# A state space layer whose convolution and skip move to TensorE and whose gate moves to VectorE

**Profiler page.** The page is one execution under the profiler, slowest core; times in us unless marked ns, Lnnn a source line. Parts: engine busy times, 40 slices in busy tenths (PEclk is TensorE's granted clock), DMA queues, the critical chain, the costliest instruction groups (busy, mean ns, idle before and its releaser), DMA issues. The chain is left out here.

```text
span 7596.0 us, 187108 instructions
## 1 busy us (share of the span) xinstructions
PE 6585.3 (87%) x69426; PEld 3590.0 (47%) x69426; DVE 5980.2 (79%) x8356; ACT 4137.5 (54%) x4543; POOL 3718.7 (49%) x1987
## 2 busy tenths in 40 slices
PE   4777776777777898999999999999999996999999
PEld 1322222222322343666666666666666662444444
DVE  6999999999998338888888888888888884444444
ACT  3454554554454444667666666666676662433333
POOL 2555555555555004767677677767676770000000
PEclk8888888888888897999999999999999997999999
DMA  2222122122221451010101000010101012121211
GB/s 88 73 67 73 64 76 70 64 76 69 67 73 61 146 166 49 10 39 9 38 10 31 15 19 28 17 31 9 38 10 37 10 33 96 50 75 50 74 52 64
DMA packets 186994, 404.43 MB, mean 53 GB/s; under 512 B 29827, under 2 KB 101855, under 8 KB 183530
## 3 DMA queue, kind: packets, MB, share of 16 engines
q1 hardware_dynamic: 186090, 392.56, 16.0%
HBM read 314.24 MB, written 78.21 MB: 52 GB/s over the span
## 5 line engine op out<-in xcount | busy, mean ns | idle before, releaser
L1235 DVE TENSOR_REDUCE at_mx<-at_ps_m 128x1 f32<-128x512 f32 x4184 | 2784.5, 691 | 521.1 <-PE at_ps_m L1326 437.9
L1225 ACT ACTIVATE at_ex<-at_ps_s,score_scale 128x1024 f32<-128x1024 f32 x2048 | 2278.0, 1115 | 1123.4 <-PE at_ps_s L1352 835.5
L1198 POOL TENSOR_TENSOR at_es<-at_ex 128x1024 f32<-128x1024 f32 x960 | 2281.3, 2378 | 935.6 <-ACT at_ex L1225 933.7
L1326 PE MATMUL at_ps_m<-at_k_max,at_q 96*32 96x512 f16 x16736 | 1840.8, 386 | 48.1 <-issue 20.8
L664 PE MATMUL l_psy<-l_st,l_ident 128*128 128x512 f32 x2064 | 1198.3, 735 | 638.7 <-POOL l_st L590 586.3
L590 POOL TENSOR_TENSOR l_st<-l_st,l_bcb 128x1024 f32<-128x1024 f32 x512 | 1203.4, 2350 | 1025.8 <-DVE l_last L482 705.5
L1352 PE MATMUL at_ps_s<-at_q,at_k_main 99*32 99x512 f16 x16392 | 1368.2, 380 | 24.0 <-issue 24.0
L1368 PE MATMUL at_ps_o<-at_ex,at_v 128*32 128x256 f32 x16384 | 1338.2, 380 | 13.5 <-issue 13.1
L504 DVE TENSOR_TENSOR_SCAN l_st<-l_dec,l_last,l_psd 128x512 f32<-128x512 f32 x1024 | 1249.2, 1259 | 0.5
L664 PEld LDWEIGHTS l_psy<-l_st,l_ident 128*128 128x128 f32 x2064 | 469.4, 237 | 1353.4 <-POOL l_st L590 732.8
L375 ACT ACTIVATE l_dec<-l_dt,l_neg_a 128x512 f32<-128x512 f32 x1024 | 652.3, 711 | 349.5 <-DVE l_st L504 349.1
(11 more groups left out here) (222 smaller groups left out, 4911.6 us busy)
## 6 DMA issues: line engine op xcount, KB each, us to landing
l_bcb<-bc_rows SPq DMA_DIRECT2D x259, 512.0 KB, 3.7
ex_gb<-gates SPq DMA_DIRECT2D x17, 2048.0 KB, 7.1
at_v<-v_rows SPq DMA_DIRECT2D x36, 512.0 KB, 4.6
v_rows<-qkv_vt SPq DMA_DIRECT2D x64, 256.0 KB, 2.9
at_k_max<-k_parts SPq DMA_DIRECT2D x108, 128.0 KB, 2.7
at_k_main<-k_parts SPq DMA_DIRECT2D x108, 128.0 KB, 2.7
at_q<-q_parts SPq DMA_DIRECT2D x198, 64.0 KB, 2.0
l_xb<-in_x SPq DMA_DIRECT2D x18, 512.0 KB, 6.1
```

Of the source, the lines that this page charges most:

```text
L1198: g.tensor_tensor(es[:, i % ES], ex[:, e], ex[:, e + 1], ALU.add).then_inc(es_ready, 1)
L1225: nc.scalar.activation(ex[:, k % EX], ps_s[:, k % 2], ACT.Exp, scale=scale_col).then_inc(ex_ready, 1)
L1235: v.tensor_reduce(mx[:, par, u // (2 * QT), u % (2 * QT):u % (2 * QT) + 1], ps_m[:, slot % BANKS], AX.X, ALU.max)\
L1326: ins = t.matmul(ps_m[rows, slot % BANKS], q_st[c % QB][0:3 * HD, s, q * P + rows.start:q * P + rows.stop], k_max[:, s, kc * T:(kc + 1) * ...
```

**Old kernel.**

| | before |
|---|---|
| time, median of 3 | 7,597.26 us (7,596.69 to 7,600.76) |
| the profiled execution, time / span | 7,597.79 / 7,596.0 us |
| whole span: TensorE, VectorE, ScalarE, GpSimd busy | 87%, 79%, 54%, 49% |
| 800 to 1,200 us: TensorE, VectorE, ScalarE, GpSimd busy | 287.2, 398.2, 202.3, 236.1 us of 400 |
| the same stretch: granted TensorE clock | 0.86 |
| VectorE's last scan of the layer ends | about 2,433 us |
| the layer's last residual ends | about 2,468 us |

**Computes.**

```python
# group norm, then layer norm, come before
xz = xs @ W_in
xin, z = jnp.split(xz, 2, axis=-1)
xc = silu(depthwise_causal_conv(xin, conv_w, 4 taps) + conv_b)
dbl = xc @ W_x
dt = jax.nn.softplus(dbl[..., :16] @ W_dt + b_dt)
Bm, Cm = dbl[..., 16:32], dbl[..., 32:]
def step(h, inp):
    dA = jnp.exp(dt_t[:, :, None] * A)
    h = dA * h + dt_t[:, :, None] * b_t[:, None, :] * x_t[:, :, None]
    y = jnp.einsum('bdn,bn->bd', h, c_t)
    return (h, y)
y = ys + xc * D_skip
y = y * silu(z)
x = x + y @ W_out
```

**Patch.** The four taps of the convolution become products on TensorE with diagonal matrices, built once at the start, and ScalarE copies the results and adds the bias. The skip term becomes the first product of the sum over states. The gate moves from GpSimd to VectorE and reads the sum from PSUM. The copies of the B, C and dt rows move from VectorE to ScalarE. The input products that make z come later, in two parts; the dt chain is one index earlier; the output product is at index 2 instead of 8, and residual at 4 instead of 10. ScalarE loads one table set that holds both exp and ln ahead of their use. In the attention layer a constant is renamed, with no other effect.

```diff
+    tap_diag = sb("tap_diag", [P, MT, TAPS, P])
+    skip_diag = sb("skip_diag", [P, MT, P])
...
-    XZ_PRODUCT = (4, 5, 6, 7)
-    XZ_COPY = (5, 6, 7, 8)
+    XZ_PRODUCT = (4, 5, 8, 13)
+    XZ_COPY = (5, 6, 9, 14)
...
-                    if n == 11:
+                    if n == 6:
                         sp.wait_ge(x1_ready, KT * (c + 1))
                         sp.dma_start(chunk_view(x1, c), xr[:]).then_inc(x1_stored, 16)
+                    if n == 11:
                         load_x(c + 2, (c + 2) % NCH)
...
-            def conv_tap0(cn):
-                act.wait_ge(xz_copied, 2 * MT * cn + MT)
-                act.wait_ge(dt_ready, cn)
-                for m in range(MT):
-                    s.activation(cv[:, m], xi[:, m, 0:T], ACT.Identity, scale=taps[:, m, 0:1],
-                                 bias=conv_b[:, m:m + 1]).then_inc(conv_first, 1)
-
-            def silus(cn, jn):
+            def copy_conv(cn, m):
+                act.wait_ge(conv_ready, MT * cn + m + 1)
+                if m == 0:
+                    act.wait_ge(dt_ready, cn)
+                s.activation(cv[:, m], psp[:, m % 2], ACT.Identity, bias=conv_b[:, m:m + 1]).then_inc(conv_copied, 1)
+
+            def silu_conv(cn, jn):
+                act.wait_ge(conv_copied, MT * (cn + 1))
+                act.wait_ge(out_ready, KT * cn)
+                s.activation(xc[jn][:], cv[:], ACT.Silu).then_inc(xc_ready, 1)
+                s.preload_act_table_set("natural_log_exp_and_others")
+
+            def silu_z(cn, jn):
                 act.wait_ge(xz_copied, 2 * MT * (cn + 1))
                 s.activation(sz[jn][:], sz[jn][:], ACT.Silu).then_inc(sz_ready, 1)
-                act.wait_ge(conv_ready, MT * (cn + 1))
-                act.wait_ge(out_ready, KT * cn)
-                s.activation(xc[jn][:], cv[:], ACT.Silu).then_inc(xc_ready, 1)
+                s.preload_act_table_set("natural_log_exp_and_others")
+
+            def keep_rows(cn):
+                G = 2 * NS
+                act.wait_ge(bc_ready, cn + 1)
+                act.wait_ge(bc_stored, 16 * cn)
+                s.activation(bcs[:], psp[0:G, 0], ACT.Copy).then_inc(bc_kept, 1)
+                s.activation(dlow[:], psp[G:G + DTR, 0], ACT.Copy).then_inc(dlow_copied, 1)
...
+            s.preload_act_table_set("natural_log_exp_and_others")
...
+                if n == 9:
+                    silu_conv(cn, jn)
+                if n == 14:
+                    log_part(cn)
                 if n in XZ_COPY:
                     copy_xz(cn, jn, 2 * XZ_COPY.index(n))
                     copy_xz(cn, jn, 2 * XZ_COPY.index(n) + 1)
-                if n == 6:
-                    conv_tap0(cn)
-                if n == 9:
-                    silus(cn, jn)
-                if n == 13:
-                    norm_group(cn + 1)
+                if n in (7, 8):
+                    copy_conv(cn, 2 * n - 14)
+                    copy_conv(cn, 2 * n - 13)
+                if n == 11:
+                    keep_rows(cn)
+                if n == 12:
                     copy_u(cn, jn, 0)
                     copy_u(cn, jn, 1)
-                if n == 14:
+                    norm_group(cn + 1)
+                if n == 13:
                     copy_u(cn, jn, 2)
                     copy_u(cn, jn, 3)
                     exp_part(cn)
                 if n == 15:
-                    log_part(cn)
+                    silu_z(cn, jn)
                     square(cn + 1)
...
-            def conv(cn, ms):
-                for k in range(1, TAPS):
-                    for m in ms:
-                        if k == 1:
-                            dve.wait_ge(conv_first, MT * cn + m + 1)
-                        else:
-                            dve.wait_ge(conv_part, (TAPS - 2) * MT * cn + (TAPS - 2) * ms[0] + len(ms) * (k - 2) + (m - ms[0]) + 1)
-                        v.scalar_tensor_tensor(out=cv[:, m], in0=xi[:, m, k:k + T], scalar=taps[:, m, k:k + 1],
-                                               in1=cv[:, m], op0=ALU.mult, op1=ALU.add)\
-                            .then_inc(conv_ready if k == TAPS - 1 else conv_part, 1)
-
-            def keep_rows(cn):
-                G = 2 * NS
-                dve.wait_ge(bc_ready, cn + 1)
-                dve.wait_ge(bc_stored, 16 * cn)
-                v.tensor_copy(bcs[:], psp[0:G, 0]).then_inc(bc_kept, 1)
-                v.tensor_copy(dlow[:], psp[G:G + DTR, 0]).then_inc(dlow_copied, 1)
             def dt_and_dtx(cn, jn):
...
-            def skip(c, jp):
+            def gate(c, jp):
                 dve.wait_ge(slot_free, NS * c + SLOTS)
-                for m in range(MT):
-                    v.scalar_tensor_tensor(out=xc[jp][:, m], in0=xc[jp][:, m], scalar=d_skip[:, m:m + 1],
-                                           in1=psy[:, m], op0=ALU.mult, op1=ALU.add).then_inc(y_skip, 1)
+                dve.wait_ge(sz_ready, c)
+                v.tensor_tensor(xc[jp][:], psy[:], sz[jp][:], ALU.mult).then_inc(y_gated, 1)
...
+            for m in range(MT):
+                for k in range(TAPS):
+                    v.tensor_scalar(tap_diag[:, m, k], ident[:], taps[:, m, k:k + 1], None, ALU.mult).then_inc(diag_ready, 1)
+                v.tensor_scalar(skip_diag[:, m], ident[:], d_skip[:, m:m + 1], None, ALU.mult).then_inc(diag_ready, 1)
...
-                if n == 7:
-                    conv(cn, (0, 1))
-                if n == 8:
-                    conv(cn, (2, 3))
-                if n == 11:
-                    keep_rows(cn)
-                if n == 15:
+                if n == 14:
                     dt_and_dtx(cn, jn)
...
-                        skip(c, 1 - j)
-                    if n == 10:
+                        gate(c, 1 - j)
+                    if n == 4:
                         residual(c)
...
-            def gate(c, jp):
-                pool.wait_ge(y_skip, MT * (c + 1))
-                pool.wait_ge(sz_ready, c)
-                g.tensor_tensor(xc[jp][:], xc[jp][:], sz[jp][:], ALU.mult).then_inc(y_gated, 1)
...
-                    if n == 5:
-                        gate(c, 1 - j)
...
-                pe.wait_ge(u_copied, MT * cn)
+                pe.wait_ge(xz_copied, 2 * MT * cn)
...
+                    pe.wait_ge(x1_ready, KT * cn)
                 elif m == 1:
                     pe.wait_ge(ln_ready, cn + 1)
+                elif m == MT or m == MT + 1:
+                    pe.wait_ge(conv_copied, MT * cn + m - 1)
+                elif m >= MT + 2:
+                    pe.wait_ge(u_copied, MT * cn + m - MT + 1)
...
+            def conv_product(cn, m):
+                if m < 2:
+                    pe.wait_ge(xz_copied, 2 * MT * cn + m + 3)
+                else:
+                    pe.wait_ge(conv_copied, MT * cn + m - 1)
+                for k in range(TAPS):
+                    ins = t.matmul(psp[:, m % 2], tap_diag[:, m, k], xi[:, m, k:k + T], start=(k == 0), stop=(k == TAPS - 1))
+                ins.then_inc(conv_ready, 1)
+
             def x_products(cn, jn):
                 pe.wait_ge(xc_ready, cn + 1)
-                pe.wait_ge(xz_copied, 2 * MT * (cn + 1))
-                pe.wait_ge(x1_ready, KT * cn)
...
-                elif m >= 2:
+                elif m == 1:
+                    pe.wait_ge(xz_copied, 2 * MT * cn + MT + 2)
+                else:
                     pe.wait_ge(u_copied, MT * cn + m - 1)
...
-                if at_end:
-                    pe.wait_ge(d_ready, KT * (c + 2))
-                else:
-                    pe.wait_ge(xz_copied, 2 * MT * (c + 2))
+                pe.wait_ge(d_ready, KT * (c + 2))
+                if not at_end:
+                    pe.wait_ge(ln_ready, c + 2)
...
-            def sum_states(c, i):
+            def sum_states(c, i, j):
                 n = (i - LAG) % NS
+                if n == 0:
+                    pe.wait_ge(y_gated, c + 1)
+                    pe.wait_ge(xc_ready, c + 1)
+                    for m in range(MT):
+                        t.matmul(psy[:, m], skip_diag[:, m], xc[j][:, m], start=True, stop=False, skip_group_check=True)
                 pe.wait_ge(hc_ready, 2 * (NS * c + i + 1))
-                if n == 0:
-                    pe.wait_ge(y_skip, MT * (c + 1))
                 for m in range(MT):
-                    ins = t.matmul(psy[:, m], ident[:], st[:, n % SLOTS, m], start=(n == 0), stop=(n == NS - 1),
+                    ins = t.matmul(psy[:, m], ident[:], st[:, n % SLOTS, m], start=False, stop=(n == NS - 1),
...
-                if n == 10:
+                if n in (6, 7):
+                    conv_product(cn, 2 * n - 12)
+                    conv_product(cn, 2 * n - 11)
+                if n == 9:
                     x_products(cn, jn)
-                if n == 12:
+                if n == 11:
                     dt_product(cn, 0)
                     dt_product(cn, 1)
-                if n == 13:
+                if n == 12:
                     dt_product(cn, 2)
                     dt_product(cn, 3)
...
```

(41 more changed lines are left out.)

**After the run.** The kernel now needs 3.8% less time.

The kernel after takes 7,308.2 us (7,304.56 to 7,310.41) against 7,597.0 us (medians of four): a ratio of 0.9618, with a 95% interval of 0.9606 to 0.963. That is 289 us less.

What follows compares the result with a forecast made beforehand. The prediction took VectorE to bound the state space layer: gains of 128, 21, 7 and 68 us sum to 224, less 10 for waits, some 4 lost at the start, about 5 gained at the end; 7,383 us, from 7,350 to 7,435.

Steps and rivals of the forecast that it cites:

- Convolution off VectorE: State space layer: 12 multiply-adds of some 0.67 us in each of 16 chunks leave VectorE, 128 us gained.
- GpSimd's gate blocks VectorE's drive products: State space layer: beside GpSimd's gate two drive products take 5.63 us instead of 1.41; moving it gains 68 us.
- Row copies 21 us and skip into gate 7 us: State space layer, VectorE: two row copies leave, 1.3 us a chunk; skip (2.7 us) becomes a gate of about 2.3 us.
- Waits for TensorE: State space layer: TensorE runs late around some indices, residual may wait up to 2 us; 10 us taken off the gain.
- The layer's ends: State space layer: start loses some 4 us to the diagonal matrices, end gains about 5 us without GpSimd's gate.
- ScalarE's table loads are off the path: Claim made about the state space layer, where ScalarE is half busy: its table loads do not set the time; no gain counted.
- The change acts in the state space layer: Claim that the change acts in the first 2,470 us, where VectorE sets the time; nothing was forecast for later layers.
- The forecast's rival: State space layer: TensorE's clock stays at half, 204 us a chunk against 144, kernel about 8,500 us; any slower outcome had 0.03.

**Why the prediction was wrong.**

The forecast was 7,383 us, between 7,350 and 7,435; the kernel took 7,308.2 us instead of 7,597.0. Of the 289 us, the forecast had 215, all in the state space layer. That layer gave 230 us. The other 58 us came from later layers, where the forecast had nothing, and 52 of them from the attention input layer, which lies between the state space layer and attention.

**Main cause of the gain, and right:** VectorE's own work set the state space layer's time, and 13 to 14 us of it in a chunk went away. From the first to the last scan the kernel took 2,301.3 us before and 2,080.9 us after, 220.4 us less, with VectorE busy 398 of 400 us in both. The forecast had 224 us there, less 10 for waits. Its terms, one by one:

- *Convolution off VectorE, 128 us.* With the convolution alone put back into the kernel after, this stretch was 125.3 us longer and the kernel took 7,429.9 us instead of 7,308.2. Right.
- *GpSimd's gate blocks VectorE's drive products, 68 us.* With the gate alone moved to VectorE in the kernel before, the drive products' busy time fell from 778.1 to 708.0 us, 70 us, and the kernel took 7,564.5 us instead of 7,599.3, although VectorE had 36.7 us more to do. Right. The group's mean of 802 ns hid it; the timeline showed one pair of 5.63 us in a chunk among pairs of 1.41, beside a gate of 4.97 us on GpSimd. The Trainium skill, page "SBUF — State Buffer", section "SBUF: two separate sides", says that VectorE with two SBUF inputs and GpSimd each lock a shared port pair for a whole instruction, while the other waits. The trace agrees: the pair took 4.2 us longer than usual, nearly the whole of the gate.
- *Row copies 21 us and skip into gate 7 us.* Not run alone. What the other two leave of 220.4 us is 220.4 - 125.3 - 70.1 = 25 us for them, against 28 forecast; with the 67.3 us by which the drive products shrank in the kernel after itself it is 28 us.

**Mis-sized, small:**

- *Waits for TensorE, 10 us.* In the loop there were none to speak of: the scans waited 1.7 us, and that for ScalarE, and the residual for nothing. TensorE's granted clock rose (0.94 instead of 0.86 from 800 to 1,200 us; 0.88 with the convolution put back on VectorE), and where it still fell, as at the skip products (mean 867 ns, 592 at full clock), VectorE stayed busy 398 of 400 us.
- *The layer's ends, 1 us gained: 4 lost at the start, 5 gained at the end.* The start lost 2.8 us, but not for the reason given. The diagonal matrices delayed VectorE's first layer norm operation by only 1.5 us, and with them built and the convolution back on VectorE the first scan started at 129.2 us, before the 131.0 of the kernel before; with the convolution on TensorE it started at 133.8. The stretch behind the last scan gained 12.5 us (34.8 to 22.3), not 5. Skip and gate took some 5 us less there, as forecast. Missed was that the last dt chain (two operations of 2.29 us) now runs before the last scan, not behind it, 4.6 us, and that TensorE finished its last sums and output products some 3 us sooner.

With these, the state space layer gave 230.1 us where 215 were forecast. That alone would have ended at 7,367 us, inside the range; with the table loads of the attention input layer put back, the kernel in fact took 7,360.4 us.

**The step that failed: "ScalarE's table loads are off the path", and "The change acts in the state space layer", so nothing for the layers behind it.** The first sentence is true of the state space layer, where ScalarE waits for VectorE before its decays. But a loaded table set outlives the layer that loaded it. The change makes the state space layer leave the set with both exp and ln, and the attention input layer, whose ln and exp alternate, then needs no load of its own: 34 loads of 1.28 us in its ln and exp, two in each chunk, became none. There they were on the path: ScalarE loads, makes the reciprocal deviation, and only then copies the PSUM bank for which TensorE waits, and TensorE sets that layer's time. The layer took 418.8 us before and 366.4 after, 52.4 us or 3.3 us a chunk. TensorE's pauses before these products shrank by 33.3 us in all, and the products took 17.0 us less, since behind 10 of the 16 pauses they had run partly at half clock (5.40 us instead of 3.70 for the same eight matmuls). So the layer gained more than the 2.6 us a chunk of two loads. Two runs show it from both sides. One line that loads the shared set before this layer, put into the kernel before, gave 7,540.5 us instead of 7,599.3, with the layer at 366.1 us. One line that loads another set there, put into the kernel after, gave 7,360.4 us instead of 7,308.2, with the layer at 418.1 us. The expert layer gained about 4 us (1,332.4 to 1,328.3 us), with 152 table loads instead of 158; it kept that gain in the first of these runs (152 loads, 1,327.9 us) and lost it in the second (158 loads, 1,334.6 us).

The Trainium skill, page "ScalarE: Activation LUTs", section "Table sets: the hidden batching unit", says that one set holds exp and ln, so that ln then exp needs one load. In these traces that holds only where that set was asked for: the kernel before loaded a set for each, 1.28 us twice in a chunk.

The forecast's rival, a TensorE that stays at half clock and takes 8,500 us, did not come; the granted clock rose.

**What to carry to other kernels.**

When a change touches state that outlives its stage (a loaded table set above all), count its users in every later stage of the program, and ask in each whether the engine is on that stage's path. A busy engine that waits for nobody is worth reading by single rows, not by means: two operations that take four times their usual time beside another engine's long one are a gain that no count of work shows. On TensorE, which had idle time, 16 more products a chunk cost next to nothing in the loop (some 2 us of 2,081); look for their price where nothing runs beside them, at the start.

**What was not expected of the hardware.**

- In the attention input layer of the kernel before, pauses of much the same length before TensorE's products (2.2 to 2.4 us, once 1.6) had two outcomes in one loop: in 10 chunks the eight matmuls behind the pause took 5.40 us, in the other 6 they took 3.70. Chunks therefore took 23.2 or 21.5 us, the first 23.6; in the kernel after, almost without the pause, all but the first took 19.4 us.
- A switch of table set cost ScalarE 1.28 us in these traces, with the next operation starting 1.30 us after the load did (2,648.04 and 2,649.34 us). The page "ScalarE: Activation LUTs" of the Trainium skill, section "What ACT_TABLE_LOAD costs", adds a drain of some 1.38 us to each switch. No such gap stands in this timeline, and the measurement decides.
- With the added products TensorE's granted clock in the state space layer rose from 0.86 to 0.94 (800 to 1,200 us), and the mean of a matmul of the sum over states fell from 733 to 635 ns: part of the added work was paid for by a faster clock. With the convolution alone put back on VectorE the granted clock was 0.88 there, so most of the rise goes with the convolution's products.
